# A four-layer graph network on one core: layer 1 takes the two layer norms beside it into its stage, and layer 3 ends in five chunks

**Profiler page.** The page is one execution under the profiler, slowest core; times in us unless marked ns, Lnnn a source line. Parts: engine busy times, 40 slices in busy tenths (PEclk is TensorE's granted clock), DMA queues, the critical chain, the costliest instruction groups (busy, mean ns, idle before and its releaser), DMA issues. The chain is left out here.

```text
span 3289.8 us, 53353 instructions
## 1 busy us (share of the span) xinstructions
PE 2532.3 (77%) x11674; PEld 1234.3 (38%) x11675; DVE 1762.3 (54%) x4730; ACT 939.9 (29%) x2011; POOL 1257.8 (38%) x1243
## 2 busy tenths in 40 slices
PE   5999866766649999987699999989959936544440
PEld 2444322222215666653233333358842203222220
DVE  3444477777774121112288888844437766544447
ACT  1222155555532110002255555532310002111101
POOL 0000077777720000001167777721118006777750
PEclk9999977777769999998899999999979965555555
DMA  4333544444432222322588888820027523333321
GB/s 140 163 163 163 208 129 143 142 128 140 139 108 74 71 81 81 100 71 105 174 261 263 263 263 263 263 83 1 1 64 215 130 71 112 93 98 99 98 82 39
DMA packets 190141, 434.65 MB, mean 132 GB/s; under 512 B 50557, under 2 KB 90500, under 8 KB 186517
## 3 DMA queue, kind: packets, MB, share of 16 engines
q0 software_dynamic: 69056, 205.60, 21.3%
q1 hardware_dynamic: 109684, 163.93, 15.9%
q10 hardware_dynamic: 11104, 61.94, 4.6%
HBM read 332.09 MB, written 99.25 MB: 131 GB/s over the span
## 5 line engine op out<-in xcount | busy, mean ns | idle before, releaser
L1660 POOL DMA_INDIRECT l2e_from_src<-message_src_table,src x392 | 379.5, 968 | 275.9 <-POOLq L1656 104.7
L823 POOL DMA_INDIRECT l_ring<-relation_table,src_type x392 | 393.0, 1003 | 130.0 <-issue 77.5
L1834 PE MATMUL l2e_edge_sum<-l2e_w_mix,l2e_mix 128*128 128x512 f32 x776 | 361.1, 608 | 27.3 <-DVE l2e_mix L1699 25.7
L408 PE MATMUL rel_pair<-rel_weights,rel_x_t 128*128 128x512 f32 x832 | 360.3, 596 | 21.8 <-DMA rel_x_t<-in_x_t 21.8
L2617 POOL DMA_INDIRECT l3a_near_ring<-attention_table,src x196 | 212.9, 1086 | 304.9 <-PE l3a_bank L2777 181.2
L1669 ACT ACTIVATE l2e_hidden<-l2e_hidden 128x512 f32<-128x512 f32 x392 | 242.2, 630 | 251.7 <-DVE l2e_hidden L1740 234.1
L1740 DVE TENSOR_TENSOR l2e_hidden<-l2e_edge_sum,l2e_from_src 128x512 f32<-128x512 f32 x392 | 256.4, 687 | 10.2 <-PE l2e_edge_sum L1834 4.4
L408 PEld LDWEIGHTS rel_pair<-rel_weights,rel_x_t 128*128 128x128 f32 x832 | 159.1, 191 | 222.3 <-issue 222.3
L1386 PE MATMUL l_summed<-acc,l_few_counts 128*128 128x512 bf16 x600 | 203.5, 385 | 40.0 <-DVE acc L1219 31.3
L1834 PEld LDWEIGHTS l2e_edge_sum<-l2e_w_mix,l2e_mix 128*128 128x128 f32 x776 | 140.5, 191 | 249.1 <-issue 158.8
L1531 POOL MEMSET acc<- 128x13312 f32 x1 | 11.2, 11192 | 558.8 <-POOLq L650 558.8
(11 more groups left out here) (423 smaller groups left out, 4257.7 us busy)
## 6 DMA issues: line engine op xcount, KB each, us to landing
relation_table<-acc ACTq DMA_DIRECT2D x26, 2048.0 KB, 6.5
l_few_counts<-adjacency_table SPq DMA_DIRECT2D x50, 416.0 KB, 3.3
adjacency_table<-l_counts SPq DMA_DIRECT2D x25, 800.0 KB
l_few_counts<-adjacency_table SPq DMA_DIRECT2D x50, 384.0 KB, 3.9
l3a_row_bytes<-edge_byte_table SPq DMA_DIRECT2D x98, 192.0 KB, 3.5
l2e_dst_all<-dst_by_group_table SPq DMA_DIRECT2D x98, 128.0 KB
l2e_mix<-in_edge_attr_t SPq DMA_DIRECT2D x98, 128.0 KB
l2e_w_mix<-message_dst_table SPq DMA_DIRECT2D x98, 128.0 KB
```

The source lines that it names most:

```text
L408: last = pe.matmul(banks[b][:], x_t[:, h, k, :], st.rel_weights[:, b, :, k, :], start=(k == 0), stop=(k == KC - 1))
L823: pool.indirect_dma_start(ring[:, t % RING, :], None, st.rel_rows, bass.IndirectOffsetOnAxis(ap=st.src_type[:, t:t + 1], axis=0)).then_inc ...
L1660: pool.indirect_dma_start(from_src[:, k, :], None, st.src_rows, bass.IndirectOffsetOnAxis(ap=st.src[:, t:t + 1], axis=0)).then_inc(src_in[ ...
L1834: pe.matmul(edge_sum[k][:], mix[:, h, k * P:(k + 1) * P], w_mix[:, h, :], start=True, stop=True).then_inc(attr_summed, 1)
```

**Old kernel.**

| what | value |
|---|---|
| median of the runs | 3295.49 us |
| the profiled execution's own time | 3291.28 us |
| its span | 3289.8 us |
| busy: TensorE / VectorE / GpSimd / ScalarE | 77% / 54% / 38% / 29% |
| granted TensorE clock, mean over the span | 0.837 of full speed |

**Reference program.**

```python
def gcn_conv(x, row, col, w, b, num_nodes):       # row, col: the edges, then one loop for each node
    h = x @ w
    deg = segment_sum(ones_like(col), col)
    dinv = where(deg > 0, rsqrt(deg), 0.0)
    out = segment_sum(h[row] * (dinv[row] * dinv[col])[:, None], col)
    return out + b

x = layernorm(x + layer0(x, ...))
h = relu(gcn_conv(x, row, col, w1, b1))           # layer 1: 256 -> 300
x = layernorm(x + gcn_conv(h, row, col, w2, b2))  #          300 -> 256
x = layernorm(x + layer2(x, ...))
# layer 3: attention with 4 heads of 64; its end:
#   out = weighted sum / sum of weights + bias; out = relu(out)
#   out = out / max(sqrt(sum(out * out, -1)), 1e-12)
x = layernorm(x + layer3(x, ...))
```

**Change tried.** Layer norms have no stage any more. Layer 1 takes the statistics of layer 0's sum at its start, cuts the first parts straight from that sum with `mean` and `rstd * dinv`, writes the normalised `x` (with `b2` added) window by window inside the loop over the second parts, and normalises its own result in six batches (five, five, five, five, three and two windows) behind the outputs of the second convolution, with roots on ScalarE. The places of the first and second parts are exchanged, since layer 0's sum must stay. Layer 3's end works on five chunks of five windows: VectorE weighs, adds `x` and takes statistics, ScalarE does ReLU, squares with their sum, roots and the normalising, and the store of a chunk is issued when its windows are done.

```diff
@@ layer1_convolutions
-        first_parts = st.acc[:].bitcast(BF16).rearrange("p (w f) -> p w f", w=NW)
-        second_parts = counts[:].rearrange("p s b d -> p (s b d)").bitcast(BF16).rearrange("p (b f) -> p b f", b=NL)
+        first_parts = counts[:].rearrange("p s b d -> p (s b d)").bitcast(BF16).rearrange("p (b f) -> p b f", b=NL)
+        second_parts = st.acc[:].bitcast(BF16).rearrange("p (w f) -> p w f", w=NW)
+        BATCHES = ((0, 5), (5, 10), (10, 15), (15, 20), (20, 23), (23, NL))
...
+            def variances(low, high):
+                of, here = stats[:, low:high, :], slice(low, high)
+                dve.tensor_tensor(total[:, here], of[:, :, 1], of[:, :, 4], ALU.add)
+                dve.tensor_tensor(square[:, here], of[:, :, 2], of[:, :, 5], ALU.add)
+                link(dve.tensor_tensor(diff[:, here], of[:, :, 1], of[:, :, 4], ALU.subtract))
+                dve.tensor_single_scalar(mean[:, here], total[:, here], 0.5, ALU.mult)
...
+                dve.tensor_single_scalar(var[:, here], var[:, here], EPS, ALU.add).then_inc(var_set, 1)
             def row_factors():
                 dve.tensor_copy(st.in_edges[:], acc[:, :, D]).then_inc(chain, 1)
                 dve.tensor_single_scalar(st.degree[:], acc[:, :, D], 1.0, ALU.add).then_inc(chain, 1)
+                for w in range(NL):
+                    last = dve.bn_stats(stats[:, w, :], acc[:, w, 0:D])
+                link(last)
+                variances(0, NL)
                 dve.wait_ge(rooted, 1)
                 dve.reciprocal(st.dinv[:], std[:]).then_inc(chain, 1)
+                dve.wait_ge(var_rooted, 1)
+                link(dve.reciprocal(rstd[:], root[:]))
                 dve.wait_ge(chain, 3)
+                link(dve.tensor_tensor(row_scale[:], rstd[:], st.dinv[:, 0:NL], ALU.mult))
+            def place(w):
+                dve.tensor_scalar(st.x[:, D * w:D * (w + 1)], acc[:, w, 0:D], mean[:, w:w + 1], rstd[:, w:w + 1],
+                                  ALU.subtract, ALU.mult).then_inc(placed, 1)
+            def shift(w):
+                here = st.x[:, D * w:D * (w + 1)]
+                dve.wait_ge(placed, w + 1)
+                dve.tensor_tensor(here, here, b2[:], ALU.add).then_inc(shifted, 1)
...
-                x = st.x[:].rearrange("p (w f) -> p w f", w=NW)
-                dve.tensor_tensor(x, x, b2[:].unsqueeze(1).broadcast_to([P, NW, D]), ALU.add).then_inc(shifted, 1)
...
+            def norm(n):
+                low, high = BATCHES[n]
+                dve.wait_ge(out_set, high)
+                for w in range(low, high):
+                    last = dve.bn_stats(stats[:, w, :], st.x[:, D * w:D * (w + 1)])
+                link(last)
+                variances(low, high)
+                dve.wait_ge(var_rooted, n + 2)
+                link(dve.reciprocal(rstd[:, low:high], root[:, low:high]))
+                for w in range(low, high):
+                    here = st.x[:, D * w:D * (w + 1)]
+                    dve.tensor_scalar(here, here, mean[:, w:w + 1], rstd[:, w:w + 1], ALU.subtract, ALU.mult).then_inc(normed, 1)
...
             def take_first_apart():
...
-                        dve.tensor_scalar(whole[:, i % SCRATCH, :], st.x[:, D * i:D * (i + 1)], st.dinv[:, i:i + 1], None,
-                                          ALU.mult).then_inc(whole_set, 1)
+                        dve.tensor_scalar(whole[:, i % SCRATCH, :], acc[:, i, 0:D], mean[:, i:i + 1], row_scale[:, i:i + 1],
+                                          ALU.subtract, ALU.mult).then_inc(whole_set, 1)
...
             def bf16_parts():
                 take_first_apart()
-                shift_x()
+                dve.wait_ge(loaded, 64)
                 add_y(0)
                 add_y(1)
                 for w in range(NL):
+                    place(w)
+                    shift(w)
                     take_second_apart(w)
                     if w + 2 < NL:
                         add_y(w + 2)
...
                 for w in range(NL):
                     dve.wait_ge(conv_sum, NL + w + 1)
...
+                    norm_behind(w)
@@ layer1
     layer1_convolutions(nc, st, ins)
-    layer_norm(nc, st, "ln1_", st.acc, WIDE)
@@ layer3_end
-        halves = slice(0, HW), slice(HW, NL)
+    CHUNK = 5
+    PARTS = NL // CHUNK
...
+            for n in range(PARTS):
+                low, high = CHUNK * n, min(CHUNK * (n + 1), full)
+                sp.wait_ge(normed, CHUNK * (n + 1))
+                sp.dma_start(out[low * P:high * P, :].rearrange("(w p) f -> p w f", p=P), x[:, low:high, :]).then_inc(stored, 16)
+            sp.dma_start(out[full * P:N, :], st.x[0:N - full * P, full * D:(full + 1) * D]).then_inc(stored, 16)
...
+            def weigh(n):
+                here = chunk(n)
+                value4, own4 = (v[:, here].rearrange("p w (a c) -> p w a c", a=HEADS) for v in (value, own))
+                dve.tensor_tensor(own4, own4, of_self[:, here].unsqueeze(3).broadcast_to([P, CHUNK, HEADS, CH]), ALU.mult)
+                link(dve.tensor_tensor(value4, value4, per_weight[:, here].unsqueeze(3).broadcast_to([P, CHUNK, HEADS, CH]),
+                                       ALU.mult))
+                link(dve.tensor_tensor(value[:, here], value[:, here], own[:, here], ALU.add))
...
+                dve.tensor_tensor(value[:, here], value[:, here], bias[:].unsqueeze(1).broadcast_to([P, CHUNK, D]), ALU.add
+                                  ).then_inc(biased, 1)
+            def add_x(n):
+                here = chunk(n)
+                dve.wait_ge(rooted, n + 1)
+                link(dve.tensor_single_scalar(norm[:, here], norm[:, here], 1e-12, ALU.max))
+                link(dve.reciprocal(per_norm[:, here], norm[:, here]))
+                for w in range(here.start, here.stop):
+                    last = dve.scalar_tensor_tensor(out=value[:, w, :], in0=value[:, w, :], scalar=per_norm[:, w:w + 1],
+                                                    in1=st.x[:, D * w:D * (w + 1)], op0=ALU.mult, op1=ALU.add)
+                link(last)
+                for w in range(here.start, here.stop):
+                    last = dve.bn_stats(stats[:, w, :], value[:, w, :])
+                link(last)
...
+            def factors(n):
+                here = chunk(n)
+                dve.wait_ge(var_rooted, n + 1)
+                link(dve.reciprocal(rstd[:, here], root[:, here]))
+                dve.scalar_tensor_tensor(out=shift[:, here], in0=mean[:, here], scalar=-1.0, in1=rstd[:, here],
+                                         op0=ALU.mult, op1=ALU.mult).then_inc(factors_set, 1)
...
+            weigh(0)
+            for n in range(PARTS):
+                if n + 1 < PARTS:
+                    weigh(n + 1)
+                if n:
+                    factors(n - 1)
+                add_x(n)
+            factors(PARTS - 1)
...
+            def norm_rows(n):
+                act.wait_ge(factors_set, n + 1)
+                for w in range(CHUNK * n, CHUNK * (n + 1)):
+                    act.activation(st.x[:, D * w:D * (w + 1)], value[:, w, :], ACT.Identity, scale=rstd[:, w:w + 1],
+                                   bias=shift[:, w:w + 1]).then_inc(normed, 1)
+            def root_var(n):
+                act.wait_ge(var_set, n + 1)
+                act.activation(root[:, chunk(n)], var[:, chunk(n)], ACT.Sqrt).then_inc(var_rooted, 1)
+            for n in range(PARTS):
+                here = chunk(n)
+                act.wait_ge(biased, n + 1)
+                act.activation(value[:, here], value[:, here], ACT.Relu).then_inc(relued, 1)
+                act.wait_ge(relued, n + 1)
+                for w in range(here.start, here.stop):
+                    last = act.activation(own[:, w, :], value[:, w, :], ACT.Square, accum_out=squares[:, w:w + 1])
+                last.then_inc(summed, 1)
+                act.wait_ge(summed, n + 1)
+                act.activation(norm[:, here], squares[:, here], ACT.Sqrt).then_inc(rooted, 1)
+                if n:
+                    root_var(n - 1)
+                    norm_rows(n - 1)
+            root_var(PARTS - 1)
+            norm_rows(PARTS - 1)
@@ layer3, build
-    layer_norm(nc, st, "ln4_", st.acc, ACC, column=NL * D)
-            layer_norm(nc, st, "ln0_", st.acc, WIDE)
-        finish(nc, st, out)
```

More of the change, by code:

```diff
@@ L643, in _ @@
             flags()
[L646 to L736, removed]
@@ L1136, in layer1_convolutions @@
         std = sb("std", [P, NW])
+        stats, total, square, diff = sb("stats", [P, NL, 6]), sb("total", [P, NL]), sb("square", [P, NL]), sb("diff", [P, NL])
+        mean, var, root, rstd = sb("mean", [P, NL]), sb("var", [P, NL]), sb("root", [P, NL]), sb("rstd", [P, NL])
+        row_scale = sb("row_scale", [P, NL])
         y, y_t, z_t = sb("y", [P, 2, D]), sb("y_t", [P, 2, KC, P]), sb("z_t", [HR, 2, HC, P])
@@ L1148, in layer1_convolutions @@
             "whole_set", "high_set", "rest_set", "mid_set", "parts_set", "half_y_set", "back_read", "cut", "half_out_set"))
```

(168 more changed lines are left out.)

**Predicted.** VectorE was taken to set the pace where the change acts, while the rest waits. Gains of 10.8, about 6.5, 17.5 and 17 us sum to 52, giving 3243 us, with a range of 3233 to 3256.

**After the run.** The edit saved 1.5% of the run time.

The changed kernel takes 3242.77 us (median of 4 runs, 3240.28 to 3249.65) against 3293.6 us of the kernel before beside it: the ratio is 0.9847, 95% interval 0.9833 to 0.9860. The profiled execution took 3240.28 us, its span is 3238.8 us, 51.0 us less than before, and the mean granted clock is 0.843 after 0.837.

A forecast was written before the change was run, and what follows sets the result against it.

The forecast's parts named there:

- Layer 3's end: End of layer 3, 83.5 us to the span's end: both reductions and the normalising pass leave VectorE; 66 us remain, gain 17.
- The first joint: Before layer 1's first split, 21.7 us: the 8.5 us normalising pass and a stage boundary leave the path, gain 10.8 us.
- The middle: Layer 1, ahead of the first y: TensorE's 6.50 us idle goes by placing and shifting row by row; gain about 6.5 us.
- The second joint: Layer 1's last output to layer 2's first load, 22.0 us: only the last batch of two rows stays, gain 17.5 us.
- batch of two and boundary together: Behind layer 1's last output: statistics, chain, root and two rows, with the stage boundary, about 4.5 us.
- That TensorE would not notice the batches: Layer 1: a batch of five costs VectorE about 5.3 us, under a convolution block's 8.1 us, so TensorE should not notice.
- the weighing passes: Layer 3's end: VectorE keeps four passes over 25,600 elements at 1.09 ns, 28 us.
- the short chains with their waits: Layer 3's end: VectorE keeps five short chains, about 13 us.
- The last chunk's rows on ScalarE: Layer 3's end: ScalarE's work hides behind VectorE except for these rows, 2 us.
- the store behind them: Layer 3's end: of the output's store only the last chunk remains, 5 us.
- The way to the slower side: Layer 1's batches hold TensorE (26 us in all), layer 3's chunks run in series (16 more): about 3302 us; slower, chance 0.02.

**Why the prediction was right, and where its sum was not.**

The forecast was 3243 us, from a gain of 52 us in four places, and the time was 3242.77 us. The main cause is as forecast: VectorE work that stood alone on the path, and four fifths of the output's store, now run beside other work. VectorE's busy time is unchanged (1762.3 and 1764.9 us), yet the changed stretches are 47.8 us shorter (10.65 - 1.46 + 7.05 + 15.72 + 15.80). The other 3.2 us between the two profiles lie in stages that the change does not touch; the changed stretches alone fall 4.2 us short of the forecast. So the mechanism held, but that the total met the forecast to 0.3 us is luck: the untouched stages, which differed by up to 9.5 us between profiles of the same code, made up for most of what was missing. With the layer 1 part alone the kernel took 0.9883 of the time before, and its stretch lost the same 32.0 us as with both parts.

- The first joint, between layer 0 and layer 1, was to lose the normalising pass (8.48 us) and a stage end, 10.8 us. It lost 10.65. What was missed stands right behind it: splitting the rows straight from the raw sum takes a mean and a factor per row instead of one factor. The groups of VectorE instructions by line (columns: busy us, mean ns of one) show it, first before, then after:

```profile
L1209 DVE TENSOR_SCALAR l_whole<-x,dinv 128x256 f32<-128x256 f32 x25 | 8.6, 348 | 0.2 <-DVE dinv L1198 0.2
```

```profile
L1181 DVE TENSOR_SCALAR l_whole<-acc,l_mean,l_row_scale 128x256 f32<-128x256 f32 x25 | 10.1, 407 | 0.6 <-DVE l_row_scale L1138 0.6
```

The operation takes 407 instead of 348 ns, 25 times, on VectorE's chain: 1.5 us, which is the whole +1.46 of that stretch.

- The middle, where TensorE waited 6.50 us for one bias addition over all rows, was to gain 6.5 us, some of it clock; it gained 7.05. The gap fell to 1.13 us, and the low clock behind it went away. With all placing and shifting put ahead of the first y (the first convolution's result for a window, on which TensorE waits there), TensorE waited 16.47 us and the stretch grew by 16.6 us: VectorE's work there is paid almost one for one.
- The second joint, between layer 1 and layer 2, was to gain 17.5 us and gained 15.7. Here a term of the sum was mis-sized: batch of two and boundary together were put at 4.5 us and measured 6.3 behind the end of the last output. The batch took 3.0; the boundary, from the last row to layer 2's first load, took 3.30 us where 0.9 had stood behind the layer norm's stage. With one batch of 25 rows in place of six the boundary took 1.21. The trace shows what holds it. VectorE's program jumps over the unused fp32 path (`dve.If(heavy > 0)`) ahead of the stage's end, and the rows of that branch and of VectorE's next one, at the stage's end, stand apart (duration in ns, first and last start in us; the third row is the core's DMA traffic from 1457.2 to 1460.1), first in the changed kernel, then with one batch:

```profile
L1260 DVEq COMPARE_BRANCH  x1: 63/63/63, 1457.2 to 1457.2; - x1
L1030 DVEq COMPARE_BRANCH  x1: 53/53/53, 1460.0 to 1460.0; - x1
q14 instruction: 1, 0.01, 1.1%
```

```profile
L1260 DVEq COMPARE_BRANCH  x1: 63/63/63, 1476.1 to 1476.1; - x1
L1030 DVEq COMPARE_BRANCH  x1: 47/47/47, 1479.9 to 1479.9; - x1
```

In the changed kernel VectorE's next instruction came 2.8 us behind the branch, 2.1 us after the last row was done (1457.91), and the core's one DMA packet in between brought instructions; the three other kernels with a last batch of two show 2.8 to 2.9 us. With one batch the branch was passed 3.8 us ahead of the last row's end, under VectorE's own work, and the next instruction followed that end at once. From there to layer 2's first load are 1.2 us in both. So 2.1 of the 3.30 us are this branch, a term that the sum did not have. The Trainium skill (Runtime: NRT & Kernel Launch, Instruction fetch mechanics) says that a taken branch whose target is not among the instruction pages at hand waits for their fetch; the trace agrees with 2.8 us and the one packet of instructions. Before the change the same branch was followed after 0.6 us, and the path that it skips has grown by the layer norm's code since; why it costs more now, and what a stage end without it takes, no run isolates.
- That TensorE would not notice the batches held: a batch of five took 4.95 us (5.3 forecast), and outputs came every 8.12 to 8.13 us with a batch between them or without. With the same norm in one batch behind the last output the joint grew by 13.2 us: running beside the convolution, not the missing stage end, makes most of this gain.
- Layer 3's end was to gain 17 us, from 83.5 to 66 counted from the first weighing pass; it gained 15.8. VectorE took 58.4 us (59 forecast), with terms that missed both ways: the weighing passes took about 29 us (28 forecast), the short chains with their waits about 10 (13 forecast). The last chunk's rows on ScalarE took 2.56 us (2 forecast) and the store behind them 6.4 us (5 forecast). With all stores held back to the last row the end grew by 7.8 us, so about half of this gain is the store. The other half, read from the rows and not tried alone, is what is left of VectorE's two reductions and normalising pass, which went to ScalarE, once the longer chains and the last chunk's rows are paid (groups of VectorE instructions before the change, columns as above):

```profile
L3042 DVE TENSOR_REDUCE l3z_squares<-l_arena 128x13 f32<-128x3328 f32 (+1 forms) x2 | 7.0, 3484 | 2.1 <-ACT l_arena L3058 2.1
L717 DVE TENSOR_SCALAR x<-acc,ln_mean,ln_rstd x26 | 8.5, 407 | 0.4 <-DVE ln_rstd L707 0.4
```

The Trainium skill (ScalarE: Activation LUTs, What ACT_TABLE_LOAD costs) puts an activation at 186 ns, 0.833 ns an element and 93 ns for each per-partition operand, which gives an estimate of 585 ns for one of the rows that ScalarE normalises; the trace agrees with a median of 586 ns.
- The way to the slower side, batches that hold TensorE and chunks that run in series, did not occur: the one wait that VectorE had for a root between chunks was 1.07 us.

**What to carry to other kernels.**

Work that one engine does alone in a stage of its own is worth moving into idle time of that engine under another's work, even when no work is saved. What stays is the tail behind the last result, so make the last batch small, price the stage's end from a stage of the same kind, and look for branches in the tail: one that was passed under work cost nothing here, and one at the end of a short tail cost 2.1 us. Put the work that the busiest engine waits for first and the work that only must be done by the end of the stage behind it. Compare stretch by stretch between the same events: stages with the same code differed by up to 9.5 us between two profiles here, more than several of the terms.

**What the runs showed of the hardware.**

- The clock after a gap: granted clock and busy time by window, first before the change behind the gap of 6.50 us, then in the changed kernel ahead of the gap of 1.13 us and behind it (columns: window, its length, then busy us and instructions of PE, PEld, DVE, ACT and POOL, then granted clock, DMA share and GB/s):

```profile
1008.20:1011.00 2.80, 2.71 (x9) 1.34 (x10) 0.43 (x2) 0.00 (x0) 0.00 (x0) 0.50 0.00 1
1011.40:1014.00 2.60, 2.60 (x19) 1.68 (x18) 0.00 (x0) 0.38 (x1) 0.00 (x0) 1.00 0.00 0
```

```profile
987.00:990.60 3.60, 3.26 (x19) 1.47 (x20) 2.95 (x9) 1.92 (x5) 0.00 (x0) 1.00 0.00 0
992.00:995.00 3.00, 2.82 (x18) 1.85 (x20) 1.04 (x3) 0.02 (x1) 0.00 (x0) 1.00 0.91 317
```

Behind 6.50 us without matmuls TensorE worked at the lower level, 1.2 GHz (0.50), for about 3 us, behind 16.47 us (with all placing and shifting ahead of the first y) for about 2.5 us, and behind 1.13 us not at all. The Trainium skill (TensorE: Matmul & The Clock Gate, Part 1: The HAM clock gate) says that an idle array is at 1.2 GHz and that activity releases it to 2.4; the trace agrees, with 0.50 behind the long gaps and 1.00 once TensorE had worked again.

- A VectorE tensor_scalar on 128 x 256 fp32 took 348 ns with one per-partition operand and 407 ns with two. The source tile is not the reason: with `x` as the source, as in the 348 ns form, the two-operand form took a median of 408 ns in layer 1's batches. The second operand brings a second operation with it, so these two are not separated.
- The store of the output (3,125 KB) took 14.4 us from its issue to the end of the span as one large transfer and a small one, and 14.6 us as five chunks and a small one issued together; issued as the rows came, 6.4 us were left behind the last issue.
